# Attention B begun on the first half of the tokens, and the state-space front moved by one state

### Which function is being tuned?

```python
x = x + L0_xattn(layernorm(x), ctx)      # attention A: 128 keys of ctx, then a dense feed-forward
x = x + L0_attn(layernorm(x))            # state-space block: in_proj, conv of 4 taps, SiLU, x_proj, scan
x = x + L0_ffn(layernorm(x))             # experts U: 8 experts, the best 2 of each token, ReLU
x = x + L1_xattn(layernorm(x), ctx)      # attention B: 128 keys of ctx, 16 heads of 8
x = x + L1_attn(layernorm(x))            # attention C: own keys
x = x + L1_ffn(layernorm(x))             # experts V: the best expert, GELU

# of the state-space block, with 16 states:
xc = silu(conv(x_in)); d_raw, Bm, Cm = split(xc @ x_proj)
delta = softplus(d_raw @ dt_proj + b)
h = exp(delta * A) * h + delta * xc * Bm;  y = sum over states of h * Cm
```

### What does the change do?

In the experts U, VectorE forms the moments of the first 16 tiles at steps 62 and 66 of 82 and clears attention B's value tiles at step 68. The four additions of the second half move from behind the loop into steps 0 to 7 of attention B, and the moments of the second 16 tiles into its steps 8 and 10; 13 steps are written out before its loop on VectorE and ScalarE. SyncE starts the first two loads of ctx before it waits for the experts' last stores. ScalarE waits for those stores before attention B's steps, and the buffer yb lies 2,192 values further on.

In the state-space front the last convolution tap goes from slot 9 to slot 8, and all that follows it a slot earlier, except deltas and inputs. The copy that makes sp_c moves from logarithm to exponential, so excess goes from slot 13 to 11, and less from 13 to 12.

```diff
-NORMS = ("A", "F0", "F1", "U", "B", "C", "V")
+NORMS = ("A", "F0", "F1", "U", "B0", "B1", "C", "V")
+            beside_pT = sb("beside_pT", [P, 2192], stack=w)
             yb = sb("yb", [P, 4, 2, YT, D], stack=w)
+        def half_variance(dve, ts):
+            variance(dve, lambda k: stats[:, ts, k], lambda k: nt[:, k, ts], mean[:, ts], s("var_ready"))
+        def half_root(act, ts, tag):
+            act.wait_ge(s("var_ready"), NORMS.index(tag) + 1)
+            nc.scalar.activation(nt[:, 1, ts], nt[:, 0, ts], ACT.Sqrt).then_inc(s("root_ready"), 1)
+        def half_correct(dve, ts, tag):
+            dve.wait_ge(s("root_ready"), NORMS.index(tag) + 1)
+            correct_root(dve, lambda k: nt[:, k, ts], rstd[:, ts])
+            dve.drain()
...
+        BODY = YC + 5
+        FIRST, SECOND = slice(0, TB), slice(TB, TILES)
...
 # attention, VectorE
-                if a != "A":
+                if own:
                     clear(dve)
+                    if a == "B" and isinstance(t, int) and t >= 0:
+                        c, k = divmod(t, 2)
+                        if c < YC // 2:
+                            experts_u["piece"](dve, YC // 2 + c, k)
+                        if t == YC:
+                            half_variance(dve, SECOND)
+                        if t == YC + 2:
+                            half_correct(dve, SECOND, "B1")
...
-                if a != "A":
+                if own:
                     moments_vector(dve, a)
...
-                steps(dve, step, LAST)
+                steps(dve, step, LAST, BODY if a == "B" else 3)
 # attention, ScalarE
-                if a != "A":
+                if own:
                     moments_scalar(act, a)
+                    if a == "B" and isinstance(t, int) and t == YC + 1:
+                        half_root(act, SECOND, "B1")
...
-                steps(act, step, LAST)
+                if a == "B":
+                    experts_u["stores_landed"](act)
+                steps(act, step, LAST, BODY if a == "B" else 3)
 # state-space, TensorE
-                         6: [conv((1, 1), (1, 2))], 7: [conv((1, 3), (0, 0))], 8: [conv((0, 1), (0, 2))],
-                         9: [conv((0, 3))], 10: [(False, project_x)], 11: [(False, project_dt)]}
+                         6: [conv((1, 1), (1, 2))], 7: [conv((1, 3), (0, 0))], 8: [conv((0, 1), (0, 2), (0, 3))],
+                         9: [(False, project_x)], 10: [(False, project_dt)]}
 # state-space, ScalarE: exponential, logarithm, slots
                     nc.scalar.activation(w, e, ACT.Copy, bias=1.0).then_inc(Z["w_ready"], 1)
+                    act.wait_ge(Z["w_ready"], c + 1)
+                    nc.scalar.activation(sp_c[:].rearrange("p m n -> p (m n)"), w, ACT.Copy, bias=-1.0
+                                         ).then_inc(Z["excess_ready"], 1)
...
-                    nc.scalar.activation(cf, wf, ACT.Copy, bias=-1.0).then_inc(Z["excess_ready"], 1)
                     nc.scalar.activation(zf, wf, ACT.Ln).then_inc(Z["ln_ready"], 1)
-                front = ((1, evacuate), (2, x_in), (3, res), (9, x_conv), (10, d_raw), (11, split), (12, exponential),
-                         (13, logarithm))
+                front = ((1, evacuate), (2, x_in), (3, res), (8, x_conv), (9, d_raw), (10, split), (11, exponential),
+                         (12, logarithm))
 # state-space, VectorE
-                front = ((11, clip), (14, deltas))
+                front = ((10, clip), (14, deltas))
 # state-space, GpSimd
-                front = ((10, split1), (11, split2), (13, excess), (13, less), (14, inputs))
+                front = ((9, split1), (10, split2), (11, excess), (12, less), (14, inputs))
 # experts
+            NORM_AT = GATHER + 2 + (K + 1) * YC // 2
+            def piece(dve, c, k):
+                add_up(dve, c, k)
+                dve.drain()
+                if k == K - 1:
+                    statistics(c)
 # experts, SyncE
-                stores_landed(NT)
+                if m == "U":
+                    phases[4]["sync_first"](sp)
+                stores_landed(sp, NT)
                 for c in range(YC // 2, YC):
                     gather(c)
 # experts, ScalarE
+                    if m == "U" and j == NORM_AT + 2:
+                        half_root(act, FIRST, "B0")
 # experts, VectorE
+                    if m == "U" and j == NORM_AT:
+                        half_variance(dve, FIRST)
+                    if m == "U" and j == NORM_AT + 4:
+                        half_correct(dve, FIRST, "B0")
+                    if m == "U" and j == NORM_AT + 6:
+                        phases[4]["clear"](dve)
...
-                for c in range(YC // 2, YC):
-                    for k in range(K):
-                        add_up(c, k)
-                        dve.drain()
-                    statistics(c)
+                if m == "V":
+                    for c in range(YC // 2, YC):
+                        piece(dve, c, 0)
```

More of the change, by code:

```diff
@@ L296, in normalised, with steps @@
                                            ALU.subtract, ALU.mult)
-        def steps(eng, step, last):
-            head = 3
+        def steps(eng, step, last, head=3):
             turns = (last - head - 2) // 2
@@ L317, in build @@
         LAST = TILES - 1
+        BODY = YC + 5
+        FIRST, SECOND = slice(0, TB), slice(TB, TILES)
+        experts_u = {}
         def attention(a):
@@ L358, in sync @@
                     return
-                if a == "B":
-                    sync_first(sp)
                 with sp.Fori(0, (TILES - 2) // 2) as i:
@@ L1296, in exponential @@
                     nc.scalar.activation(w, e, ACT.Copy, bias=1.0).then_inc(Z["w_ready"], 1)
+                    act.wait_ge(Z["w_ready"], c + 1)
+                    nc.scalar.activation(sp_c[:].rearrange("p m n -> p (m n)"), w, ACT.Copy, bias=-1.0
+                                         ).then_inc(Z["excess_ready"], 1)
                 def logarithm(c, q):
                     act.wait_ge(Z["w_ready"], c + 1)
-                    zf, wf, cf = (x[:].rearrange("p m n -> p (m n)") for x in (zc, sp_w, sp_c))
-                    nc.scalar.activation(cf, wf, ACT.Copy, bias=-1.0).then_inc(Z["excess_ready"], 1)
+                    zf, wf = (x[:].rearrange("p m n -> p (m n)") for x in (zc, sp_w))
                     nc.scalar.activation(zf, wf, ACT.Ln).then_inc(Z["ln_ready"], 1)
-                front = ((1, evacuate), (2, x_in), (3, res), (9, x_conv), (10, d_raw), (11, split), (12, exponential),
-                         (13, logarithm))
+                front = ((1, evacuate), (2, x_in), (3, res), (8, x_conv), (9, d_raw), (10, split), (11, exponential),
+                         (12, logarithm))
                 table = {}
@@ L1538, in experts, with stores_landed, add_up, statistics @@
             GATHER = NTB + NIN
+            NORM_AT = GATHER + 2 + (K + 1) * YC // 2
             B_T, B_UP, B_DN, B_LG, B_RK = (0, 1), (2, 3, 4, 5), (6, 7), (2, 3), (4, 5)
+            def stores_landed(eng, tiles):
+                for p in range(NYS):
+                    eng.wait_ge(Z[f"st{p}"], base[f"st{p}"] + 16 * tiles // NYS)
+            def add_up(dve, c, k):
+                x = X[:, c * YT:(c + 1) * YT, :]
+                if k == 0:
+                    dve.wait_ge(Z[f"yb_in{c % 4}"], base[f"yb_in{c % 4}"] + 16 * K * (c // 4 + 1))
+                last = nc.vector.tensor_tensor(x, x, yb[:, c % 4, k, :, :], ALU.add)
+                if k == K - 1:
+                    last.then_inc(Z["yb_used"], 1)
+            def statistics(c):
+                if K == 2:
+                    for t in range(c * YT, (c + 1) * YT):
+                        take_stats(X, t)
+            def piece(dve, c, k):
+                add_up(dve, c, k)
+                dve.drain()
+                if k == K - 1:
+                    statistics(c)
             def in_order(eng, step):
@@ L1599, in gather @@
                                      ).then_inc(Z[f"yb_in{c % 4}"], 16)
-                def stores_landed(tiles):
-                    for p in range(NYS):
-                        sp.wait_ge(Z[f"st{p}"], base[f"st{p}"] + 16 * tiles // NYS)
                 rows_there(1)
@@ L1608, in sync @@
                     if j == GATHER:
-                        stores_landed(NTB)
+                        stores_landed(sp, NTB)
                     if GATHER <= j < GATHER + YC // 2:
@@ L1914, in bias_down @@
                     last.then_inc(Z["y_ready"], 1)
[L1916 to L1928, removed]
                 def step(j, q):
@@ L1938, in step @@
                         if part < K:
-                            add_up(c, part)
+                            add_up(dve, c, part)
                         else:
                             statistics(c)
+                    if m == "U" and j == NORM_AT:
[4 more added lines that the diff above has]
+                        phases[4]["clear"](dve)
                 take_weights(0, 0)
@@ L1977, in gpsimd @@
```

(6 more changed lines are left out.)

### Where does the old version spend its time?

The page is one execution under the profiler, slowest core; times in us unless marked ns, Lnnn a source line. Parts: engine busy times, 40 slices in busy tenths (PEclk is TensorE's granted clock), DMA queues, the critical chain, the costliest instruction groups (busy, mean ns, idle before and its releaser), DMA issues.

```text
span 1955.9 us, 55979 instructions
## 1 busy us (share of the span) xinstructions
PE 1633.7 (84%) x20443; PEld 1088.0 (56%) x20475; DVE 1291.8 (66%) x2784; ACT 976.9 (50%) x2260; POOL 811.3 (41%) x557
## 2 busy tenths in 40 slices
PE   4999997668779878977755999499999879998696
PEld 3777775433333333432244888376666556666586
DVE  5666665849889888989973446455555556666533
ACT  2555556567667676666422555243433333332354
POOL 0111113626777787677636744211111022231563
PEclk9999998888889889989966999699999989998698
DMA  5000030000000000000002332200000300000233
GB/s 141 15 16 13 16 108 2 1 1 1 0 1 1 1 0 1 0 0 1 0 31 67 91 100 57 63 18 13 13 16 13 101 3 0 0 0 2 66 90 109
DMA packets 91586, 57.26 MB, mean 29 GB/s; under 512 B 15880, under 2 KB 85379, under 8 KB 91456
## 3 DMA queue, kind: packets, MB, share of 16 engines
q1 hardware_dynamic: 80128, 40.87, 8.1%
q0 software_dynamic: 7168, 12.71, 2.0%
q10 hardware_dynamic: 4160, 2.10, 0.4%
HBM read 38.71 MB, written 19.01 MB: 30 GB/s over the span
## 4 chain that ended last, share of the span: by engine, by line
PE 62%; issue 10%; DVE 7%; POOL 7%; POOLq 5%; ACT 3%; DMA 3%; SPq 2%; DVEq 2%; ACTq 0%
PE PS L494 7%; PE PS L1215 6%; PE PS L1684 4%; PE PS L531 4%; PE PS L1673 4%; PE PS L499 4%; PE PS L538 3%; PE PS L521 3%; PE PS L1161 2%; PE PS L452 2%; POOL hC L1480 2%; POOL rows_by_expert L1958 2%; PE PS L548 2%; PE PS L395 2%; PE PS L472 2%
## 5 line engine op out<-in xcount | busy, mean ns | idle before, releaser
L843 POOL TENSOR_TENSOR qexp<-qT,mask 128x512 f32<-128x512 f32 (+1 forms) x96 | 127.3, 1326 | 711.6 <-DVE qT L640 449.9
L1480 POOL TENSOR_TENSOR hC<-hs,Cb 128x1024 f32<-128x1024 f32 x128 | 301.8, 2357 | 131.7 <-DVE hs L1402 80.3
L1402 DVE TENSOR_TENSOR_SCAN hs<-dA,PS 128x512 f32<-128x512 f32 x256 | 297.4, 1203 | 1.9 <-POOL hC L1480 1.9
L1215 PE MATMUL PS<-hC,ident 128*128 128x512 f32 x512 | 265.0, 643 | 10.8 <-POOL hC L1480 7.9
L652 DVE TENSOR_REDUCE negm<-PS 128x8 bf16<-128x1024 f32 (+1 forms) x160 | 194.9, 1218 | 57.4 <-PE PS L452 53.2
L803 ACT ACTIVATE pT<-PS 128x512 f32<-128x512 f32 x192 | 107.4, 595 | 163.2 <-PE PS L499 103.0
L1313 ACT ACTIVATE dA<-delta,Aneg 128x504 f32<-128x504 f32 x256 | 167.9, 705 | 28.1 <-DVE delta L1360 27.6
L1395 DVE TENSOR_TENSOR PS<-u,PS 128x512 f32<-128x512 f32 x256 | 163.5, 684 | 13.0 <-PE PS L1227 6.6
L1215 PEld LDWEIGHTS PS<-hC,ident 128*128 128x128 f32 x512 | 102.6, 206 | 121.3 <-issue 100.4
L1684 PE MATMUL PS<-E_W,hT 128*128 x1024 | 141.8, 282 | 13.5 <-issue 11.1
L494 PE MATMUL PS<-qexp,kT 32*128 32x256 f32 x1024 | 144.9, 400 | 3.9 <-ACT pT L800 1.6
(11 more groups left out here) (280 smaller groups left out, 3319.1 us busy)
## 6 DMA issues: line engine op xcount, KB each, us to landing
xin<-rows_by_expert SPq DMA_DIRECT2D x128, 65.0 KB
ctxb<-in_ctx SPq DMA_DIRECT2D x64, 128.0 KB, 2.1
E_W<-in_ffn_W SPq DMA_DIRECT2D x32, 256.0 KB, 5.3
yb<-rows_by_token_U SPq DMA_DIRECT2D x16, 256.0 KB, 4.1
rows_by_expert<-zrows SPq DMA_DIRECT2D x32, 65.0 KB
X<-in_x ACTq DMA_DIRECT2D x4, 512.0 KB, 6.7
yb<-rows_by_token_V SPq DMA_DIRECT2D x8, 256.0 KB, 3.3
out<-X SPq DMA_DIRECT2D x8, 256.0 KB, 2.7
```

What stands on the lines that cost most here:

```text
L843: nc.gpsimd.tensor_tensor(qexp[:, p, 0:QN].rearrange("p (b h q) -> p b h q", b=BPT, h=HG), qT[:, p, :].rearrange("p (b q) -> p b q", b=BPT ...
L1215: last = nc.tensor.matmul(PS[:, B_Y[m], :], ident[:], hC[:, n % NX, m, :], start=n == 0, stop=n == DSTATE - 1)
L1402: nc.vector.tensor_tensor_scan(hs[:, n % NH, m, :], dA[:, n % NA, m, :, :].rearrange("p b q -> p (b q)"), PS[:, B_X + m, :], 0.0, ALU.mult ...
L1480: nc.gpsimd.tensor_tensor(hC[:, n % NX, :, :], hs[:, n % NH, :, :], Cb[:, n % 2, :].unsqueeze(1).to_broadcast([P, HALVES, CHUNK]), ALU.mul ...
```

### How fast was the old version?

| | |
|---|---|
| time, median of 3 runs | 1956.24 us (1955.26 to 1957.47) |
| profiled execution, own time | 1957.68 us |
| its span | 1955.9 us |
| mean granted TensorE clock | 0.921 |
| PE busy | 1633.7 us (84%) |
| DVE busy | 1291.8 us (66%) |
| ACT busy | 976.9 us (50%) |
| POOL busy | 811.3 us (41%) |

### What did the forecast say?

Limits: VectorE's 23.3 us gap at the seam, then TensorE in attention B; GpSimd nearly full from slot 9 in state-space chunks. Seam 22 + 3 - 4 - 2 = 19; 1956 - 19 - 14 = 1923 us, range 1910 to 1939.

### What happened to the run time?

Change in run time: -1.1%.

| | before | after |
|---|---|---|
| time, median | 1956.86 us (4 runs, 1955.26 to 1959.67) | 1935.91 us (4 runs, 1930.88 to 1937.18) |
| ratio | | 0.9887, 95% interval 0.9868 to 0.9906 |
| span of the profiled execution | 1955.9 us | 1933.2 us |
| mean granted TensorE clock | 0.921 | 0.920 |

The kernel is 21 us faster. The seam first: the timeline of the kernel after (start, length, engine, line, operation), with the rows that answer to the earlier trace rows, and TensorE's first transposition of attention B.

What follows compares the result with a forecast made beforehand.

Steps and rivals of the forecast that it cites:

- The largest term: Seam between experts U and attention B: about 22 us of VectorE's 23.3 us gap go.
- two smaller ones: Attention B: 3 us gained by the clock, about 2 us charged; state-space front: 2 us in each of seven chunks, 14 us.
- The main cause: Seam between experts U and attention B: VectorE normalises tile 0 after one small memset, about 22 of 23.3 us go.
- The price in the experts' loop: Last 20 expert steps: some 5 us of added VectorE work, where VectorE and TensorE are nearly full, costs about 4 us.
- The terms for attention B: Attention B: an estimated 3 us gained by the clock, about 2 us lost to sums, statistics, second moments and root.
- a clock that no longer falls in the gap: TensorE at attention B's start: the idle that dropped the clock goes, an estimated 3 us gained.
- The root: ScalarE in attention B's first steps: included in the about 2 us charged there, with no size of its own.
- The step that missed by most: State-space chunks: earlier corrections remove VectorE's 3.91 us wait before deltas; 2 us counted in each of seven, 14 us.

### Why was the prediction right, and which of its terms missed?

The forecast was 1923 us, 33 us off 1956, in a range of 1910 to 1939. The kernel took 1935.91 us, 21 us off, a ratio of 0.9887 (0.9868 to 0.9906): faster as forecast and inside the range, with two thirds of the gain. The largest term came true, and two smaller ones did not.

**The main cause held.** The gain comes from the gap between the experts and attention B. VectorE used to wait 7.3 us for the gathered rows of the second half, add them, clear tiles and form moments before the first normalised tile, and TensorE stood for 24.3 us. The forecast took about 22 us of 23.3 away; the trace shows 22.7 (23.34 us before, 0.65 us after). With the state-space front put back the kernel was still 16.4 us faster than before (1940.66 beside 1957.02 us). With only the additions of the second half put back behind the experts' loop, the gap was 18.0 us and the kernel took 1951.84 us, 15.9 us more than the changed kernel and no longer measurably faster than before (ratio 0.9990, 0.9971 to 1.0008). So the deferral of the additions, which takes the wait for the last stores and gathers off the path, is what counts: 17.3 us of the 22.7.

**The price in the experts' loop held.** About 4 us were forecast for moments and a clear inside a loop in which TensorE and VectorE are both nearly full; the 80 tiles took 177.4 instead of 173.4 us. All six traces with this work in the loop have them 3.8 to 4.9 us longer than the two traces without it. In the six, half clock (a granted clock of 0.50) was granted for 3.4 us of the loop, in the two for none of it.

**The terms for attention B were mis-sized.** The forecast gave back 3 us for a clock that no longer falls in the gap and charged 2 us for the additions, moments and root, a gain of 1. Measured: a loss of 2.4 us from the first normalised tile to the last transposition. The start gained nothing: its first three intervals between normalised tiles took 24.9 us and now take 24.7 us. The clock fell there anyway, without the long idle time ahead of it: from the end of the experts' last scaling at 1229.37 to 1232.10 us TensorE was busy for 1.28 us of 2.73 us, and then it was granted half clock for 6.8 us. Two more traces in which the same instructions got half clock for 13.7 us there took 3.3 us longer over attention B (285.1 us), so 2.4 us is the small end of this loss. The additions themselves cost nothing: two steps that hold one each took 18.24 us, and as much in the kernel where the additions had been put back.

The root was dearer than thought. In attention B ScalarE needs the exponential's table, so a square root there costs two table loads of 1.28 us, in a step where the exponentials are what TensorE needs next; TensorE stood 1.14 us and then worked at half clock, and the step took 12.0 us. With the root left out it took 9.3 us. In one kernel with the root the clock did not fall behind it, and the step took 10.5 us: about 1.2 us is the price of the loads and 1.5 us that of the clock. The Trainium skill says in "ScalarE: Activation LUTs", section "Table sets: the hidden batching unit", that calls should be batched by table set, since an exponential followed by a square root loads twice. By that rule the trace agrees, with two loads for one activation of 0.22 us. The Trainium skill puts a switch, in section "What ACT_TABLE_LOAD costs" of the same page, at about 1.28 us for the load and 1.38 us more for a drain; here the activation began 0.01 us after the end of the load, so only the 1.28 us are seen.

**The step that missed by most is the state-space front.** The forecast read that VectorE waits 3.91 us in each chunk before deltas, the slot that makes delta, called GpSimd nearly full behind it, and counted 2 us a chunk, 14 us in all. The chunks gave 7.9 us (473.5 to 465.7 us for seven), and the kernel with the front alone moved was 6.1 us faster (1950.89 us). The mechanism was as described and the size was off. The wait of 27.4 us in all is gone, but VectorE waits 11.7 us more for TensorE's broadcasts and 7.2 us more for GpSimd's u.

What the sum had no term for is TensorE's clock inside the chunks. Over the seven it was granted half clock for 76 us before and for 86 us after. Where a chunk of the moved front had 6.8 us of half clock it took 66.0 to 66.4 us, up to 2.3 us less than the 68.3 us before, which is the size that was forecast. With 10.2 us, as before the change, it took 67.1 to 67.7 us; with 13.7 or 17.1 us, 67.5 to 68.2 us. The same front took 464.3 to 468.8 us for seven chunks in four traces, a gain of 4.7 to 9.2 us. No run holds the clock fixed, so how much of the added half clock the moved slots cause and how much is chance stays open.

The waits that came in place of the old one lie in the two halves of a chunk. In the first, TensorE works without a pause from the turn, where it turns the next chunk's normalised tiles, to the last tap. The third tap in slot 8 lengthens this: the scans' products wait 0.86 us for TensorE there, as this row of the changed kernel's timeline shows. In the same chunk with a tap left out they do not.

```profile
611.23 1.29 DVE L1421 TENSOR_TENSOR PS<-u,PS 128x512 f32<-128x512 f32 x2 [0.86 <-PE PS L1251]
```

In the second, GpSimd is nearly full: 25.4 of 28.6 us in one chunk of the changed kernel (617.5 to 646.1 us). Both were tested by leaving work out, against chunks of the moved front that also had 6.8 us of half clock. Without one tap of 0.86 us a chunk was 0.8 us shorter; without GpSimd's first correction, which cut 2.14 us, it was 1.2 us shorter. The sums over seven chunks fell by more, 8.1 and 12.6 us, as half clock fell too, from 86 us to 66 and 57 us. Moving operations by a slot shortens neither queue; it only takes out what either had stood idle.

**What was not in the sum:** 1.2 us before the experts and 2.0 us in attention C and experts V, against 1.7 us gained ahead of the state-space phase. No code of those stretches changed, and the executions of one kernel differ by as much (1930.88 to 1937.18 us).

### What carries over to other kernels?

When a phase ends in a store, a gather and an addition, ask which half of the data the next phase really needs first: here the additions, with the wait for their rows, cost 17 us behind the loop and about nothing in steps where another engine was the limit.

A wait that ends last is not worth its own length. Of the 3.91 us before deltas at most 2.3 us a chunk came back, because the next instructions then waited for two other engines, and on average 1.1 us, because TensorE got half clock for longer. Adding up the next engine's work alone would not have shown this: in one chunk before the change GpSimd was busy 27.7 of the 33.5 us around that point (616.1 to 649.6 us), which leaves 5.7 us idle, more than the wait.

A rare activation from another table set belongs where ScalarE has nothing that TensorE waits for. Its own 0.22 us is no measure of its price: here it was 2.7 us, of which 1.5 us for the clock that fell behind it.

### What did the runs show of the hardware that was not expected?

The granted clock at the start of attention B differed from trace to trace, though the instructions there were the same. In the changed kernel half clock was granted for 6.8 us, twice for 6.8 us with the front put back, and for 20.5 us with the root left out; the third interval between normalised tiles took 9.47, 11.68 and 12.73 us in these three. At the head of the state-space phase it was 20.5 us at half clock from 430 us on in the changed kernel, and 30.7 us from 426 us on with a tap left out, and the first u came 6.4 us later. Nothing in either edit reaches that stretch. The Trainium skill calls this run-variable in "TensorE: Matmul & The Clock Gate", section "What's actually happening", since the monitor runs freely against the kernel; these runs agree, with 6.8 to 20.5 us for the same instructions.

In a kernel of 2 ms this hid an effect of 8 us almost completely: with the tap left out the kernel took 1934.98 us, beside 1935.91 us. A change of under half a per cent is better read from a stretch of the trace, cut at its own instructions, than from the time. But the stretch itself is not free of it, as the same seven chunks took 464.3 to 468.8 us; so it is compared over several traces, or between parts with the same granted clock.
